# Cross-attention with narrow heads: results kept transposed and moved by small transfers, inverses spread over channels, fp32r turns of the maxima

## What was changed

The matmuls that turn the sums and the four transposes of a batch are gone, and with them ScalarE's copies of their results. The copied sums now have two buffers; the synchronising engine moves their rows, still transposed, by eight small transfers a unit, issued ahead of the bulk loads of values and keys: four of 16 rows of 256 values into a tile of channels by queries, and four that spread one row of 256 denominators over 8 partitions of 32 values. Once for each batch GpSimd adds the two halves, VectorE adds the denominators and inverts them (128x32), two transfers in series bring the inverses through DRAM to every channel, and VectorE multiplies (128x512), in the second unit of the next batch; the projection moves to step 7 of that unit. The maxima's rows are turned by two fp32r matmuls over 128 columns of weights, mostly zeros, in place of four fp32 ones with two.

```diff
@@ -1654,22 +1655,17 @@
     uses = []
     if step == 2 and n == 0:
         uses.append(("normed", B - 1))
-    if step == 3 and n:
-        uses.append(("turned", n - 1))
     if step == 4 and n == XN_QUERY_3:
         uses.append(("query", B - 1))
-    if n and n % XN_PAIRS == 0:
-        if step == 10:
-            uses.append(("out", n // XN_PAIRS - 1))
-        if step == 12:
-            uses.append(("projected", n // XN_PAIRS - 1))
+    if n > XN_PAIRS and n % XN_PAIRS == 1 and step == 7:
+        uses.append(("projected", n // XN_PAIRS - 1))
     if step == 14 and n + 1 < XN_N:
         uses.append(("shift", n + 1))
     return uses
 
 
 XN_FIRST = [("normed", 0), ("query", 0), ("normed", 1), ("normed", 2), ("query", 1), ("shift", 0), ("query", 2), ("row", 0)]
-XN_LAST = [("turned", XN_N - 1), ("out", B - 1), ("projected", B - 1)]
+XN_LAST = [("projected", B - 1)]
 
 
 def narrow_numbers():
@@ -1728,13 +1724,13 @@
          "Q": sb("q_stack", [P, 2, XN_PAIRS, S], F32R),
          "K": [k.xn_keys] + [sb(f"k_words{i}", [P, S2]) for i in range(1, XN_KSLOTS)], "V": sb("v", [P, 2, XN_KT * 2 * XN_VW + XN_VPAD]),
          "peaks": sb("peaks", [P, 2, QT, 2, CH]),
-         "neg": sb("neg_max", [P, 2, QT * 2]), "neg_words": sb("neg_words", [P, QT * 2, 2], F32R),
-         "sel": sb("sum_of_halves", [P, XN_HALF]), "sums": sb("sums", [P, S]), "turned": sb("turned", [P, QT, 2, XN_W]), "rsum": sb("rsum", [P, QT, 2]),
-         }
+         "neg": sb("neg_max", [P, 2, QT * 2]), "neg_words": sb("neg_words", [P, QT, 2, XN_HALF], F32R),
+         "ident": sb("identity_words", [P, P], F32R), "sums": sb("sums", [P, 2, S]),
+         "den": sb("denominators", [P, 2, S // XN_SPREAD]), "rsum": sb("rsum_by_channels", [P, KD, S])}
 
     late = k.moe_mixT[:].rearrange("p e s -> p (e s)")
     t["weights"] = late[:, 0:16 * S].rearrange("p (i a t s) -> p i a t s", i=4, a=2, t=2)
-    t["O"] = late[:, 16 * S:20 * S].rearrange("p (i q d) -> p i q d", i=2, q=QT)
+    t["O"] = late[:, 16 * S:20 * S].rearrange("p (c i s) -> p c i s", c=KD, i=2)
     t["OT"] = late[:, 20 * S:22 * S].rearrange("p (c s) -> p c s", c=KD)
     t["proj"] = late[:, 22 * S:24 * S].rearrange("p (q d) -> p q d", q=QT)
     return t
...
+    def head_rows(n):
+
+        b, pair = n // XN_PAIRS, n % XN_PAIRS
+        sp.wait_ge(s.acc, n + 1)
+        if n:
+            sp.wait_ge(s.o_in, 64 * n)
+            sp.wait_ge(s.den_in, 64 * n)
+        if b and pair == 0:
+            sp.wait_ge(s.o, b)
+        for a in range(2):
+            head = 2 * pair + a
+            c, first = head * XN_DH // P, head * XN_DH % P
+            for half in range(2):
+                at = XN_W * (2 * half + a)
+                sp.dma_start(t["O"][first:first + XN_DH, c, half, :], t["sums"][at:at + XN_DH, n % 2, :]
+                             ).then_inc(s.o_in, 16)
+                sp.dma_start(t["den"][head * XN_SPREAD:(head + 1) * XN_SPREAD, half, :],
+                             t["sums"][at + XN_DH:at + XN_VW, n % 2, :].rearrange("o (e s) -> o e s", e=XN_SPREAD)
+                             ).then_inc(s.den_in, 16)
+
+    def spread_inverses(b):
+
+        sp.wait_ge(s.den, 2 * (b + 1))
+        sp.dma_start(Rd[b].rearrange("h (e s) -> (h e) s", e=XN_SPREAD), t["den"][:, 0, :]).then_inc(s.r_out, 16)
+        sp.wait_ge(s.r_out, 16 * (b + 1))
+        for c in range(KD):
+            heads = Rd[b, c * P // XN_DH:(c + 1) * P // XN_DH]
+            sp.dma_start(t["rsum"][:, c, :], heads[:, None, :].to_broadcast([P // XN_DH, XN_DH, S])).then_inc(s.r_in, 16)
 
...
@@ -1806,6 +1833,7 @@
     ffn_weights_sp(k)
     causal_early_sp(k)
     for n in range(XN_N):
+        head_rows(n)
         if n + 2 < XN_N:
             sp.wait_ge(s.sum, XN_STEPS * (n + 1))
             load_values(n + 2)
@@ -1817,6 +1845,8 @@
             sp.wait_ge(s.made, XN_USE["exp", n, XN_STEPS - 1, 1] + 1)
             load_keys(n + XN_KSLOTS, 0)
             load_keys(n + XN_KSLOTS, 1)
+        if n % XN_PAIRS == XN_PAIRS - 1:
+            spread_inverses(n // XN_PAIRS)
 
 
 def narrow_pool(k, t, sems):
@@ -1845,22 +1875,24 @@
         pool.wait_ge(s.neg, m + 1)
         if m:
             pool.wait_ge(s.made, XN_USE["shift", m - 1] + 1)
-        pool.tensor_copy(t["neg_words"][:, :, 0], t["neg"][:, m % 2, :]).then_inc(s.words, 1)
+        neg = t["neg"][:, m % 2, :].rearrange("p (q a) -> p q a", a=2)
+        pool.tensor_copy(t["neg_words"][:, :, :, XN_SHIFT], neg).then_inc(s.words, 1)
         pool.wait_ge(s.words, 2 * m + 1)
-        pool.tensor_tensor(t["neg_words"][:, :, 1], t["neg"][:, m % 2, :], t["neg_words"][:, :, 0].bitcast(F32),
+        pool.tensor_tensor(t["neg_words"][:, :, :, XN_SHIFT + 1], neg, t["neg_words"][:, :, :, XN_SHIFT].bitcast(F32),
                            ALU.subtract).then_inc(s.words, 1)
 
-    def normalised(n):
-        b, pair = n // XN_PAIRS, n % XN_PAIRS
-        pool.wait_ge(s.rsum, n + 1)
-        if b >= 2 and pair == 0:
-            pool.wait_ge(s.made, XN_USE["out", b - 2] + 1)
-        pool.tensor_tensor(t["O"][:, b % 2, :, 2 * pair * XN_DH:2 * (pair + 1) * XN_DH].rearrange(
-            "p q (h n) -> p q h n", h=2), t["turned"][:, :, :, 0:XN_DH],
-            t["rsum"][:, :, :, None].to_broadcast([P, QT, 2, XN_DH]), ALU.mult).then_inc(s.o, 1)
+    def halves(b):
+
+        pool.wait_ge(s.o_in, 64 * XN_PAIRS * (b + 1))
+        if b:
+            pool.wait_ge(s.made, XN_USE["projected", b - 1] + 1)
+        pool.tensor_tensor(t["OT"], t["O"][:, :, 0, :], t["O"][:, :, 1, :], ALU.add).then_inc(s.halves, 1)
 
     pool.memset(t["V"][:, :, XN_KT * 2 * XN_VW:], 0.0).then_inc(s.pads, 1)
     pool.wait_ge(s.pads, 1)
+    pool.tensor_copy(t["neg_words"][:].rearrange("p q a r -> p (q a r)"), k.zero[:, 0:1].to_broadcast([P, QT * P])
+                     ).then_inc(s.pads, 1)
+    pool.wait_ge(s.pads, 2)
     zeros(0)
     zeros(1)
     query(0)
...
-        if n:
-            normalised(n - 1)
+        if n and n % XN_PAIRS == 0:
+            halves(n // XN_PAIRS - 1)
         if n == 0:
             pool.wait_ge(s.taken, XN_USE["row", 0] + 1)
             pool.tensor_tensor(t["row"][:], t["row"][:], t["bo"][:], ALU.add).then_inc(s.row, 1)
...
@@ -1952,41 +1983,21 @@
     def shift_rows(m):
         free("shift", m)
         pe.wait_ge(s.words, 2 * (m + 1))
-        for a in range(2):
-            for q in range(QT):
-                last = pe.matmul(PS[narrow_rows(a, XN_SHIFT, XN_LOW), narrow_bank("shift", m), q * P:(q + 1) * P],
-                                 t["neg_words"][:, q * 2 + a, :].bitcast(F32), k.ident[:], start=True, stop=True)
-        last.then_inc(s.made, 1)
-
-    def turned(n):
-        free("turned", n)
-        pe.wait_ge(s.acc, n + 1)
         for q in range(QT):
-            last = pe.matmul(PS[:, narrow_bank("turned", n), q * XN_HALF:(q + 1) * XN_HALF],
-                             t["sums"][:, q * P:(q + 1) * P], t["sel"][:], start=True, stop=True)
-        last.then_inc(s.made, 1)
-
-    def transposed_out(b):
-        free("out", b)
-        pe.wait_ge(s.o, XN_PAIRS * (b + 1))
-        for c in range(KD):
-            for q in range(QT):
-                col = (c * QT + q) * P
-                last = pe.transpose(PS[:, narrow_bank("out", b), col:col + P], t["O"][:, b % 2, q, c * P:(c + 1) * P],
-                                    k.ident[:])
+            last = pe.matmul(PS[:, narrow_bank("shift", m), q * P:(q + 1) * P],
+                             t["neg_words"][:, q, :, :].rearrange("p a r -> p (a r)"), t["ident"][:], start=True, stop=True)
         last.then_inc(s.made, 1)
 
     def projected(b):
         free("projected", b)
-        pe.wait_ge(s.taken, XN_USE["out", b] + 1)
+        pe.wait_ge(s.o, b + 1)
         for q in range(QT):
             for c in range(KD):
                 last = pe.matmul(PS[:, narrow_bank("projected", b), q * D:(q + 1) * D], t["OT"][:, c, q * P:(q + 1) * P],
                                  t["wo"][:, c, :], start=(c == 0), stop=(c == KD - 1))
         last.then_inc(s.made, 1)
 
...
-    def turned(n):
-        bank = made("turned", n)
-        if n:
-            act.wait_ge(s.o, n)
-        act.copy(t["turned"][:].rearrange("p q h n -> p (q h n)"), bank[:, 0:QT * XN_HALF]).then_inc(s.taken, 1)
-
-    def transposed_out(b):
-        act.copy(t["OT"].rearrange("p c s -> p (c s)"), made("out", b)).then_inc(s.taken, 1)
-
     def projected(b):
         bank = made("projected", b)
         if b:
             act.wait_ge(s.x, b)
         act.copy(t["proj"].rearrange("p q d -> p (q d)"), bank).then_inc(s.taken, 1)
 
...
@@ -2149,11 +2150,13 @@
 
     def accumulated(n):
         act.wait_ge(s.sum, XN_STEPS * (n + 1))
-        if n:
-            act.wait_ge(s.made, XN_USE["turned", n - 1] + 1)
-        act.copy(t["sums"][:], PS[:, XN_ACC, 0:S]).then_inc(s.acc, 1)
+        if n >= 2:
+            act.wait_ge(s.o_in, 64 * (n - 1))
+            act.wait_ge(s.den_in, 64 * (n - 1))
```

(44 more changed lines are left out.)

## What the kernel has to compute

```python
x = x + _L1_xattn_ref(_layernorm(x, axis=-1), ctx_1024, ctx_1024, ...)

def _L1_xattn_ref(query, key, value, Wq, bq, Wk, bk, Wv, bv, Wo, bo):
    ...
    q = split_heads(query @ Wq.T + bq)
    k = split_heads(key @ Wk.T + bk)
    v = split_heads(value @ Wv.T + bv)
    scores = jnp.einsum('bhqd,bhkd->bhqk', q, k) / np.sqrt(HEAD_DIM)
    weights = jax.nn.softmax(scores, axis=-1)
    out = jnp.einsum('bhqk,bhkd->bhqd', weights, v)
    out = out.transpose(0, 2, 1, 3).reshape(b, -1, D_MODEL)
    return out @ Wo.T + bo
```

## Baseline

| what | value |
|---|---|
| time, median of three runs | 2056.87 us (2049.39 to 2059.18) |
| the profiled execution: time, span | 2050.63 us, 2049.3 us |
| first and last exponential of this layer | 1165.2 us, 1849.8 us |
| busy in the span: TensorE, VectorE, ScalarE, GpSimd | 88%, 74%, 59%, 12% |
| busy in 1463 to 1485 us: TensorE, VectorE, ScalarE, GpSimd | 21.95, 20.65, 19.31, 0.68 of 22.00 us |
| TensorE's granted clock and the DMA engines' share there | 1.00, 0.53 |
| maxima reductions of this layer (VectorE, 128x1024) | 512, 1225 ns each |
| exponentials (ScalarE, 128x512) | 1024, 597 ns each |
| key loads, issue to landing | 384, median 6.7 us |
| value loads; key words' stores of another layer, issue to landing | median 4.8 us; 2.4 us |

### Its profile

How to read it: one execution, slowest core, us unless ns; L and a number is a source line. 1 busy time by engine, 2 the same in 40 slices (tenths; PEclk the granted TensorE clock), 3 DMA queues, 4 the chain that set the end, 5 groups by cost and what they waited for, 6 DMA issues and landing times. The chain is left out here.

```text
span 2049.3 us, 33466 instructions
## 1 busy us (share of the span) xinstructions
PE 1809.4 (88%) x12885; PEld 1237.3 (60%) x12885; DVE 1514.7 (74%) x1789; ACT 1216.8 (59%) x2167; POOL 237.8 (12%) x270
## 2 busy tenths in 40 slices
PE   7998898888888885899998899999999999998764
PEld 5777785456555653778887455555555555555523
DVE  6655644379988994566655789989989999993475
ACT  1333332577677653353433288888888888884363
POOL 4313301000000000232221000010010000000000
PEclk8999999999999997999999899999999999998887
DMA  9889833157655752121214945665547555400000
GB/s 361 300 306 340 316 124 98 63 208 260 239 177 210 258 198 70 62 69 65 86 32 83 202 87 97 120 105 105 107 85 130 97 107 104 85 24 6 0 1 20
DMA packets 164205, 276.99 MB, mean 135 GB/s; under 512 B 16832, under 2 KB 92864, under 8 KB 156880
## 3 DMA queue, kind: packets, MB, share of 16 engines
q1 hardware_dynamic: 162320, 274.36, 47.6%
q10 hardware_dynamic: 1728, 0.49, 0.2%
HBM read 186.45 MB, written 88.08 MB: 134 GB/s over the span
## 5 line engine op out<-in xcount | busy, mean ns | idle before, releaser
L2190 DVE TENSOR_REDUCE xn_peaks<-psum 128x2 f32<-128x1024 f32 x512 | 622.7, 1225 | 62.2 <-PE psum L2008 57.6
L2147 ACT ACTIVATE moe_mix_transposed<-psum 128x512 f32<-128x512 f32 x1024 | 552.7, 597 | 68.2 <-PE psum L2013 36.5
L2013 PE MATMUL psum<-xn_q_stack,xn_k_words 50*128 50x256 f32 x2048 | 379.1, 308 | 8.6 <-ACT xn_q_whole L2111 4.5
L2008 PE MATMUL psum<-xn_k_words,xn_q_stack 50*128 50x512 f32 x1024 | 374.3, 452 | 5.3 <-DMA xn_q_stack<-q_rows 3.3
L2013 PEld LDWEIGHTS psum<-xn_q_stack,xn_k_words 50*128 50x128 f32 x2048 | 250.6, 186 | 204.7 <-ACT moe_mix_transposed L2147 178.3
L2045 PE MATMUL psum<-moe_mix_transposed,xn_v 128*32 128x256 f32 x4096 | 329.1, 393 | 1.9 <-issue 0.3
L2008 PEld LDWEIGHTS psum<-xn_k_words,xn_q_stack 50*128 50x128 f32 x1024 | 185.8, 185 | 13.1 <-DVE xn_peaks L2190 7.8
L1133 DVE TENSOR_TENSOR_SCAN mx_state<-mx_decay,mx_state 128x1024 f32<-128x1024 f32 x64 | 151.5, 2368 | 4.2 <-POOL mx_decay L858 4.2
L321 PE MATMUL psum<-xw_ctx_natural,xw_weights_transposed 128*128 128x256 f32 x512 | 124.3, 388 | 14.6 <-DVE xw_weights_transposed L473 14.3
L2045 PEld LDWEIGHTS psum<-moe_mix_transposed,xn_v 128*32 128x32 f32 x4096 | 81.7, 108 | 74.1 <-issue 7.8
L723 ACT ACTIVATE ctx_k_words<-psum,ctx_bk 128x512 fp32r<-128x512 f32 x128 | 86.5, 684 | 56.7 <-PE psum L153 34.9
(11 more groups left out here) (321 smaller groups left out, 2631.8 us busy)
## 6 DMA issues: line engine op xcount, KB each, us to landing
xn_k_words<-k_words SPq DMA_DIRECT2D x384, 128.0 KB, 6.7
ctx_words<-xw_ctx_transposed_words SPq DMA_DIRECT2D x64, 512.0 KB, 7.0
ctx_chunk_words<-ctx_words SPq DMA_DIRECT2D x64, 512.0 KB, 5.3
k_words<-ctx_k_words SPq DMA_DIRECT2D x128, 256.0 KB, 2.4
v_all<-ctx_v SPq DMA_DIRECT2D x32, 544.0 KB, 3.1
xn_v<-v_all SPq DMA_DIRECT2D x32, 544.0 KB, 4.8
xw_mask<-in_mask_BxSxS_ik SPq DMA_DIRECT2D x8, 2048.0 KB, 7.6
xw_ctx_natural<-in_ctx SPq DMA_DIRECT2D x32, 512.0 KB, 6.5
```

The lines of the kernel that those rows point to most:

```text
L2008: return pe.matmul(PS[:, 2 * (x % 2) + a, :], Q[narrow_rows(a), m // XN_PAIRS % 2, m % XN_PAIRS, q * P:(q + 1) * P], K[m % XN_KSLOTS][narr ...
L2013: return pe.matmul(PS[:, narrow_bank("exp", n, step, a), half * S:(half + 1) * S], K[n % XN_KSLOTS][narrow_rows(a), kt * P:(kt + 1) * P], ...
L2147: act.activation(t["weights"][:, step % 4, a, :, :], bank.rearrange("p (t s) -> p t s", t=2), ACT.Exp, scale=XN_SCALE).then_inc(s.taken, 1)
L2190: dve.tensor_reduce(t["peaks"][:, m % 2, q, :, c], PS[:, 2 * (x % 2):2 * (x % 2) + 2, :], AX.X, ALU.max).then_inc(s.top_read, 1)
```

## Forecast, written ahead of the run

VectorE was taken to bound the main loop's 20.97 us unit. 1.01 us saved in some thirty units, less 5 us at the layer's end: 2056.9 - 30 + 5, about 2032 us, 8 chances in 10 between 2021 and 2042.

## On the chip

The kernel needs nearly the same time, 0.34% less.

The changed kernel takes 2050.62 us (median of 19 runs, 2035.24 to 2056.17) against 2057.34 us for the kernel before (19 runs); the ratio is 0.9966, with a 95% interval of 0.9952 to 0.9981. The forecast was 2032 us. Ten more runs beside another 19 of the kernel before gave 2046.87 us and a ratio of 0.9959 (0.9927 to 0.9991).

What follows compares the result with a forecast made beforehand.

Steps and rivals of the forecast that it cites:

- VectorE sets the unit, and the turn of the sums and its idle time go: In a main-loop unit VectorE is the bound; removing the sums' turn, its ScalarE copy and the reciprocal saves 0.76 us.
- The maxima's turn shrinks by 0.25 us: In each unit two fp32r matmuls replace eight fp32 records, saving 0.25 of 0.46 us idle time; ScalarE's copies stay.
- Batch boundaries are even: Once a batch, about 0.9 us of added VectorE work is balanced by removing four transposes and a 0.59 us copy.
- The end gives back 5 us: At the layer's end, three transfers in series with arithmetic take about 8 us where 3.2 passed before, giving back 5.
- The strongest way to the slower side: Small transfers or the waiting synchronising queue delay the keys 1.5 us in each of 32 units, making 2080 us; slower: 0.05.

## Looking back

### Why the prediction was wrong

The direction was right and the size was not: 25 us were forecast and 6.7 us came (2057.34 to 2050.62 us). The main cause of the small gain is that most of what the units gained, 21 us, was given back by the small transfers: 9.8 us at the end of the layer, and 0 to 19 us at the three boundaries between batches, 4.4 in the first trace. (What a boundary costs is counted as the three units around it less three ordinary ones; in the kernel before the three cost 9.8 us in all.) Of the 18 us by which the forecast missed, about 9 are the unit, whose gain was put at 30 us, about 5 the end, and 4 to 7 the boundaries. With the last transfers issued from two queues, denominators first, and the inverses' store put ahead of the key loads, the end took 9.68 us in place of 13.01 and the boundaries 9.9 in place of 14.2. The kernel then took 2039.84 us, a ratio of 0.9936 (0.9906 to 0.9965) in place of 0.9966 (0.9952 to 0.9981).

**VectorE sets the unit, and the turn of the sums and its idle time go.** Half right. The idle time went, and a unit fell from 20.98 to 20.28 us, but the gain was read from the wrong engine: VectorE's whole idle time behind a turn was counted. The turn of the sums was put at 0.76 us and gave 0.57: with only the maxima's turn put back as before the unit was 20.41 us. TensorE's own timeline in the kernel before had the better figure; it shows the start of the values' matmuls, step by step:

```profile
1472.08 0.64 PE L2045 MATMUL psum<-moe_mix_transposed,xn_v 128*32 128x256 f32 x8
...
1473.90 0.64 PE L2045 MATMUL psum<-moe_mix_transposed,xn_v 128*32 128x256 f32 x8
...
1475.13 0.64 PE L2045 MATMUL psum<-moe_mix_transposed,xn_v 128*32 128x256 f32 x8
```

The step with the turn lasts 1.82 us, the next one 1.23: the turn costs 0.59. TensorE was busy for 21.95 of 22.00 us and VectorE for 20.65, so TensorE was bound at least as closely. The unit followed TensorE's step, which the turn lengthens.

**The maxima's turn shrinks by 0.25 us.** About twice too large: with the old turn put back the unit grew by 0.13 us. The fp32r form has two records in place of eight, but their weights fill all 128 columns. The timeline of all engines in the changed kernel:

```profile
1488.57 0.64 PE L2056 MATMUL psum<-moe_mix_transposed,xn_v 128*32 128x256 f32 x8
1489.13 0.30 PEld L1987 LDWEIGHTS psum<-xn_identity_words,xn_neg_words 128*128 128x128 f32 x2 [0.41 <-ACT moe_mix_transposed L2148]
...
1489.51 0.49 PE L2019 MATMUL psum<-xn_k_words,xn_q_stack 50*128 50x512 f32 x1
```

The loads begin 0.56 us after the values' matmuls did, and the next matmuls follow 0.38 us later. With the old turn put back, its loads of two columns began 0.25 us after the values' matmuls (1497.00 behind 1496.75), so part of the old turn was hidden under them. The Trainium skill, "TensorEngine Tiling (Array Packing)", Key Properties, says that a change of tiling mode drains TensorE. The full-width load's start agrees with it, as do the ordinary steps, in which the scores' 128-column loads begin 0.57 us after the values' matmuls (1487.90 behind 1487.33). The forecast counted less than the whole idle time here because ScalarE's two copies of 0.37 us stay; what part they have in it was not tried.

**Batch boundaries are even.** The forecast called the work added once for each batch even with the work removed, and gave the small transfers no wait behind the bulk loads. This step failed in the changed kernel and holds once the transfers do not wait. The added work was sized well: with the inverses' store put ahead of the key loads the three boundaries cost 9.9 us, as before (9.8). In the changed kernel the store of the inverses stands behind twelve key loads and lands up to 8.0 us after its issue, and 1.4 us after it at the layer's end, where no key load is in flight. At the second boundary VectorE waits 1.87 us for the inverses, with the reductions behind it. The Trainium skill, "DMA: Bandwidth & Descriptors", Queues, rings and completion order, says that the synchronising engine's queue has one ring on each DMA engine, consumed in ring order. The landings of 1.4 to 2.9 us with the store ahead of the key loads agree.

The cost varies with the execution: the waits differ (0.54 to 2.52 us where there was one), and TensorE's granted clock can fall behind a wait. In five traces with the store behind the keys the three boundaries cost between 9.9 and 28.6 us, 16.9 on average. That is 7 us more than in the kernel before.

**The end gives back 5 us.** It gave back 9.8: from the end of the last sums' copy to the projection it was 13.01 us in place of 3.21. Landings and arithmetic, forecast at about 8 us, came to 8.0 (13.01 less 5.03). That this part came out so well is partly luck: the transfers in series were put at 2 to 2.4 us each, and by the trace the last denominators took 1.1 us, the store of the inverses 1.4 and their loads 3.3. What was left out is the issue: eight transfers at 0.54 and 0.65 us each on one engine, 5.03 us, before the last denominators can land. With the transfers issued from two queues, denominators first, the stretch was 9.69, 9.68 and 9.71 us in three traces. The Trainium skill, "DMA: Bandwidth & Descriptors", Issuing engines are not separate DMA queues, calls the time saved by issuing from several engines "usually small relative to the DMA itself"; here the eight issues take 5.03 us, and VectorE's addition starts 1.06 us after the last of them, so for such small transfers the measurement decides against it.

**The strongest way to the slower side.** It was that the small transfers, or the queue that waits for sums and inverses, delay the keys. It went the other way round: the keys delayed the small transfers. A key wait of 1.5 us a unit did not appear; the ordinary unit is 20.28 us in every trace with the new turn of the maxima.

The sum with measured terms: 30 units at 0.70 give 21.0, less 9.8 at the end and 4.4 to 7 at the boundaries, leaves 4 to 7 us, and about 1 more with the last unit and the hundredths left out; 6.7 were measured, with an interval of 3.9 to 9.9. What the layer's start adds is open, since there is one trace of the kernel before.

### What to carry to other kernels

Price a chain of small transfers by its issues on the engine that makes them, as well as by its landings, and put first the ones that the longest chain waits for. A small transfer on a critical chain belongs ahead of the bulk loads on its queue, and also the second one of the chain: here the moves of the rows were in front, and the store of the inverses was not. Read what inserted work costs from the step of the engine that does it: here that gave 0.59 us for a turn that was worth 0.57, and the idle time of another engine behind it 0.71.

### What the runs showed of the hardware

A boundary with a short wait can cost many times the wait. At one boundary VectorE waited 1.69 us, TensorE was busy for 4.55 of 6.00 us, and its granted clock then was 0.54 over 6 us and 0.77 over the next 32, a mixture of its two levels of 1.2 and 2.4 GHz. Within these 32 us, from 1563 to 1574, it was 0.50, the lower level: the steps last 2.16 us there in place of 1.23, although TensorE is busy for all of the 11 us. The boundary cost 10.5 us more than in the kernel before. Behind a wait of 0.92 us in another trace the steps were 2.16 us as well, at a granted clock of 0.50 from 1380 to 1393; behind waits of 0.54 and 1.09 us they kept 1.23. What decides between the two is not shown.

A transfer of 1 KB from one partition to eight took 0.65 us to issue, more than the 0.39 us of a 544 KB load on the same queue. Issued from both queues at once, two such transfers took 1.30 us on the synchronising engine, as they do alone, and 2.17 on ScalarE. Whether ScalarE takes as long alone was not measured.
